# A fused Mamba block and gated MLP: first norm in transposed form, second norm's scaling on ScalarE

### Which function is being tuned?

```python
# x is (32, 256, 128): 32 sequences of 256 rows, all float32
def mamba(x):
    x_ssm, z = split(x @ W_in.T, 2)                      # 256 channels each
    x_ssm = silu(causal_conv4(x_ssm) + conv_b)
    proj = x_ssm @ W_x.T
    B, C = proj[..., :16], proj[..., 16:32]
    dt = softplus(proj[..., -1:] * W_dt[:, 0] + b_dt)
    # for each of 256 channels and 16 states, along time:
    h = exp(dt * A) * h + (x_ssm * dt) * B
    y = sum_over_states(h * C) + x_ssm * D_param
    return (y * silu(z)) @ W_out.T

def ffn(x):                                              # 128 -> 512 -> 512 -> 512 -> 128
    h = silu(x @ w1.T * s1) * (x @ w2.T * s2)
    h = gelu(h @ h1.T * sh1)
    h = gelu(h @ h2.T * sh2)
    return h @ w3.T * s3

x = layernorm(x + mamba(x))                              # the first norm
x = layernorm(x + ffn(x))                                # the second norm
```

### Which lines change?

The output projection now lands transposed (model dimension on partitions, 512 columns). ScalarE squares it in one instruction, TensorE sums the squares over the partitions by a matmul with ones, ScalarE forms Ln and Exp (-1/2), and VectorE multiplies straight into x1T at step 6 instead of 5; the four transposes, the copy of x1T and GpSimd's power for the first norm go. z's second half has a bank of its own (G0) from block 3 on, and its matmul and copy come earlier. The second norm's scaling goes from VectorE to four ScalarE instructions in the rounds that have a scan. GpSimd's product of step 15 stands ahead of its taps; ScalarE's second filling of X stands at step 2 instead of 3; the table with Ln and Exp is loaded ahead after the two gelus of step 1; the last quarter of the last MLP layer comes late in round 15 as well.

```diff
+        def bank_z(b, c):
+            return G0 if c == 1 and b > 2 else G2
-        BOUT, BX1, BW3 = Y1, Y1, G0
+        BOUT, BVAR, BW3 = Y1, G2, G0
...
# GpSimd
-                    if v == 3 and back:
-                        rsqrt(var1, ve1, rs1, s_var1, F + 1, s_rs1, 2 * F + 2)
...
-                    if v == 15 and intake and back:
-                        for i in range(POOL_TAPS):
-                            add_tap0(I, i)
...
                     if scan:
                         output_term(j, v)
+                    if v == 15 and intake and back:
+                        for i in range(POOL_TAPS):
+                            add_tap0(I, i)
...
# ScalarE
+            def scale_rows(b):
+                act.wait_ge(s_rs2, 2 * b + 2)
+                for t in range(NT):
+                    last = nc.scalar.activation(yo[:, t, :], tile_of(BW3, t), ACT.Copy, scale=rs2[:, t:t + 1])
+                last.then_inc(s_yo, 1)
...
                     if v == 9 and scan and not front:
+                        scale_rows(T)
                         fill_X(j, 2)
...
                         copy_rows(A)
+                        if tail:
+                            scale_rows(T)
                         softplus_lines(A, 0)
...
-                    if v == 3 and scan and j > 0:
+                    if v == 2 and scan and j > 0:
                         fill_X(j, 1)
...
                     if v == 3 and back:
                         act.wait_ge(s_op, F + 1)
-                        variances(x1, lambda t: tile_of(BOUT, t), var1, range(NT), s_var1)
+                        nc.scalar.activation(xn[:], BOUT, ACT.Square, scale=DM ** -0.5).then_inc(s_sq, 1)
...
                             gelu(g2, BH2[2], s_h2, s_g2, T, 2, 1)
+                            act.preload_act_table_set("natural_log_exp_and_others")
...
+                    if v == (3 if tail else 4) and back and front:
+                        copy_z(A, 1)
...
                     if v == 5 and back:
-                        act.wait_ge(s_x1t, F + 1)
-                        nc.scalar.activation(x1T[:, F % 2, :], BX1, ACT.Copy).then_inc(s_x1c, 1)
...
+                        act.wait_ge(s_var1, F + 1)
+                        nc.scalar.activation(xn[:], BVAR, ACT.Ln, bias=eps[:, 0:1]).then_inc(s_ln1, 1)
+                        act.wait_ge(s_ln1, F + 1)
+                        nc.scalar.activation(xn[:], xn[:], ACT.Exp, scale=-0.5).then_inc(s_rs1, 1)
...
# VectorE
+            def norm1(b):
+                dve.wait_ge(s_rs1, b + 1)
+                nc.vector.tensor_tensor(x1T[:, b % 2, :], BOUT, xn[:], ALU.mult).then_inc(s_x1, 1)
...
-                        if v == 5 and back:
-                            scaled(x1, BOUT, rs1, s_rs1, 2 * F + 2).then_inc(s_x1, 1)
...
-                        if v == 9 and tail:
-                            scaled(yo, BW3, rs2, s_rs2, 2 * T + 2).then_inc(s_yo, 1)
+                        if v == 6 and back:
+                            norm1(F)
...
# TensorE
-                for t in range(NT):
-                    nc.tensor.matmul(tile_of(BOUT, t), tile_of(xres[:], t), cent[:], start=(t == 0), stop=False, skip_group_check=True)
-                for t in range(NT):
-                    for c in range(NC):
-                        last = nc.tensor.matmul(tile_of(BOUT, t), tile_of(gT[:, c, :], t), wout_sb[:, c, :],
-                                                start=False, stop=(c == NC - 1), skip_group_check=True)
+                nc.tensor.matmul(BOUT, cent[:], xres[:], start=True, stop=False)
+                for c in range(NC):
+                    last = nc.tensor.matmul(BOUT, wout_sb[:, c, :], gT[:, c, :], start=False, stop=(c == NC - 1))
                 last.then_inc(s_op, 1)
...
+            def sum_squares(b):
+                pe.wait_ge(s_sq, b + 1)
+                nc.tensor.matmul(BVAR, ones[:].to_broadcast([P, P]), xn[:], start=True, stop=True).then_inc(s_var1, 1)
...
+                    if v == 3 and tail and front:
+                        pe.wait_ge(s_g2, 4 * T + 3)
+                        z_proj(A, 1)
                     if v == 3 and tail:
                         pe.wait_ge(s_g2, 4 * T + 1)
                         hidden(BH2[3], h2_sb, 3, g1, s_g1, s_h2, T)
...
                     if v == 4 and back:
-                        turn_x1(F)
+                        if front:
+                            pe.wait_ge(s_zc, 2 * A + 2)
+                        else:
+                            pe.wait_ge(s_g2, 4 * T + 2)
+                        pe.wait_ge(s_one, 1)
+                        sum_squares(F)
...
                     if v == 6 and back:
-                        pe.wait_ge(s_x1c, F + 1)
-                        if front:
-                            pe.wait_ge(s_zc, 2 * A + 2)
+                        pe.wait_ge(s_x1, F + 1)
```

More of the change, by code:

```diff
@@ L109, in build @@
         gT = sb("gT", [P, NC, TB])
-        x1 = sb("x1", [P, NT, DM])
-        wout_raw = x1[:].rearrange("p a b -> p (a b)")[:, 0:DI]
-        diagD = x1[:].rearrange("p (a c) b -> p a c b", a=2)[:, 1, :, :]
+        xn, ones = sb("xn", [P, TB]), sb("ones", [P, 1])
+        wout_raw = xn[:, 0:DI]
+        diagD = xn[:, DI:].rearrange("p (c b) -> p c b", c=NC)
         rep_sb = gT[:, 1, 0:PARITIES * P].rearrange("p (e m) -> p e m", e=PARITIES)
@@ L128, in build @@
         w3_raw = hid[:, 3, :]
-        var1, ve1, rs1 = sb("var1", [P, NT]), sb("ve1", [P, NT]), sb("rs1", [P, NT])
         var2, ve2, rs2 = sb("var2", [P, NT]), sb("ve2", [P, NT]), sb("rs2", [P, NT])
@@ L144, in build @@
         s_warm = sem("s_warm")
+        s_one = sem("s_one")
         s_zero, s_aexp, s_aneg = sem("s_zero"), sem("s_aexp"), sem("s_aneg")
@@ L168, in build @@
         s_gate, s_op = sem("s_gate"), sem("s_op")
-        s_var1, s_rs1, s_x1, s_x1t, s_x1c = sem("s_var1"), sem("s_rs1"), sem("s_x1"), sem("s_x1t"), sem("s_x1c")
+        s_sq, s_var1, s_ln1, s_rs1, s_x1 = sem("s_sq"), sem("s_var1"), sem("s_ln1"), sem("s_rs1"), sem("s_x1")
         s_ga, s_sg, s_up, s_upc, s_hid = sem("s_ga"), sem("s_sg"), sem("s_up"), sem("s_upc"), sem("s_hid")
@@ L197, in build @@
         BROWS, BDT = G1, G2
-        BZ = G2
-        BOUT, BX1, BW3 = Y1, Y1, G0
+        def bank_z(b, c):
+            return G0 if c == 1 and b > 2 else G2
+        BOUT, BVAR, BW3 = Y1, G2, G0
         BGATE = (G2, G1, Y1, G2)
@@ L205, in build @@
         BH1_2 = (GY[:, 0:2, :], GY[:, 2:4, :])
-        BH2_2 = GY[:, 1:3, :]
+        BH2_2 = (GY[:, 1:3, :],)
         BLAST = (U[0][:], U[1][:], X[:], Y0)
@@ L443, in _ @@
             nc.gpsimd.memset(eps[:], EPS).then_inc(s_zero, 1)
+            nc.gpsimd.memset(ones[:], 1.0).then_inc(s_one, 1)
             pool.wait_ge(s_win, 16)
@@ L562, in copy_z @@
                 act.wait_ge(s_z, 2 * b + 1 + c)
-                nc.scalar.activation(zs[:, b % 2, c, :], BZ, ACT.Copy).then_inc(s_zc, 1)
+                nc.scalar.activation(zs[:, b % 2, c, :], bank_z(b, c), ACT.Copy).then_inc(s_zc, 1)
             def silu_z(b):
@@ L715, in run @@
                         if scan:
-                            gelu(g2, flat(BH2_2), s_h2, s_g2, T, 0, 2)
+                            gelu(g2, flat(BH2_2[0]), s_h2, s_g2, T, 0, 2)
                             gelu(g2, BH2[2], s_h2, s_g2, T, 2, 1)
+                            act.preload_act_table_set("natural_log_exp_and_others")
                         else:
@@ L724, in run @@
                         copy_z(A, 0)
-                    if v == 4 and tail and not front:
-                        for m in ((3,) if scan else (2, 3)):
+                    if v == 4 and tail and not scan:
+                        for m in (2, 3):
                             gelu(g2, BH2[m], s_h2, s_g2, T, m, 1)
+                    if v == (3 if tail else 4) and back and front:
+                        copy_z(A, 1)
                     if v == 5 and front and not back:
@@ L731, in run @@
                         act.preload_act_table_set("natural_log_exp_and_others")
-                    if v == 5 and front:
+                    if v == 5 and front and not back:
                         copy_z(A, 1)
                     if v == 5 and back:
-                        act.wait_ge(s_x1t, F + 1)
-                        nc.scalar.activation(x1T[:, F % 2, :], BX1, ACT.Copy).then_inc(s_x1c, 1)
+                        if front and not tail:
+                            act.preload_act_table_set("natural_log_exp_and_others")
+                        if j == 1:
+                            act.wait_ge(s_zero, 3)
+                        act.wait_ge(s_var1, F + 1)
+                        nc.scalar.activation(xn[:], BVAR, ACT.Ln, bias=eps[:, 0:1]).then_inc(s_ln1, 1)
+                        act.wait_ge(s_ln1, F + 1)
+                        nc.scalar.activation(xn[:], xn[:], ACT.Exp, scale=-0.5).then_inc(s_rs1, 1)
                     if v == 6:
@@ L751, in run @@
```

(24 more changed lines are left out.)

### What does the profiler show before the change?

One profiled execution on the slowest core, in us unless ns is written; L12 is line 12 of the kernel. 1 busy time (PEld: TensorE's weight loads), 2 busy tenths in 40 slices (PEclk: granted clock), 3 DMA queues, 4 the chain that ended last, 5 costly groups with the idle time before them and its releaser, 6 DMA issues.

```text
span 1013.3 us, 13725 instructions
## 1 busy us (share of the span) xinstructions
PE 960.7 (95%) x3874; PEld 427.7 (42%) x3874; DVE 931.6 (92%) x1117; ACT 871.7 (86%) x1497; POOL 877.6 (87%) x529
## 2 busy tenths in 40 slices
PE   7947899999999999999999999999999999989998
PEld 3313335353444435344443535344443534434454
DVE  3799999999999999999999999999999999999500
ACT  5396899999999999999999999999999999987341
POOL 3588998989999898999999899999989899979420
PEclk9686999999999999999999999999999999999999
DMA  6969395794939497693949679493939769393000
GB/s 213 246 184 283 100 279 146 203 247 118 285 95 281 123 246 201 161 276 98 279 102 270 163 205 245 125 275 104 296 104 250 197 164 270 98 277 81 1 11 11
DMA packets 110718, 185.18 MB, mean 183 GB/s; under 512 B 12977, under 2 KB 23729, under 8 KB 110641
## 3 DMA queue, kind: packets, MB, share of 16 engines
q1 hardware_dynamic: 110112, 183.98, 68.6%
q10 hardware_dynamic: 528, 0.32, 0.1%
HBM read 162.23 MB, written 22.02 MB: 182 GB/s over the span
## 4 chain that ended last, share of the span: by engine, by line
issue 44%; DVE 41%; PE 10%; POOL 3%; ACT 1%; DVEq 0%; DMA 0%; POOLq 0%; ACTq 0%
DVE hb L865 21%; DVE U L854 16%; PE GY L951 6%; POOL pb L407 2%; DVE gT L805 1%; DVE conv L794 1%; DVE x L810 1%; PE GY L942 1%; PE GY L1008 1%; PE GY L898 1%; ACT dA L515 0%; DMA win_sb<-win_d 0%; PE GY L983 0%; PE GY L958 0%; PE GY L955 0%
## 5 line engine op out<-in xcount | busy, mean ns | idle before, releaser
L407 POOL TENSOR_TENSOR pb<-hb,crep 128x1024 f32<-128x1024 f32 x256 | 602.1, 2367 | 34.8 <-DVE hb L865 30.6
L865 DVE TENSOR_TENSOR_SCAN hb<-dA,U 128x512 f32<-128x512 f32 x512 | 594.3, 1203 | 0.0
L515 ACT ACTIVATE dA<-dtr,negA 128x510 f32<-128x510 f32 x500 | 325.8, 716 | 16.7 <-DVE hb L865 15.1
L854 DVE TENSOR_TENSOR U<-X,xdr 128x512 f32<-128x512 f32 x500 | 318.3, 683 | 0.0
L951 PE MATMUL GY<-g,h_sb 128*128 128x512 f32 x512 | 234.2, 601 | 0.0
L951 PE MATMUL GY<-hid,h_sb 128*128 128x512 f32 x512 | 228.3, 599 | 1.7 <-ACT dts L583 1.0
L951 PEld LDWEIGHTS GY<-g,h_sb 128*128 128x128 f32 x512 | 93.5, 190 | 138.2 <-issue 138.2
L951 PEld LDWEIGHTS GY<-hid,h_sb 128*128 128x128 f32 x512 | 93.8, 190 | 136.5 <-issue 123.0
L942 PE MATMUL GY<-pb,sel_sb 128*32 128x512 f32 x1024 | 138.7, 614 | 11.6 <-POOL pb L407 11.6
L469 POOL TENSOR_TENSOR hid<-hid,g 128x512 f32<-128x512 f32 x64 | 80.6, 1273 | 8.7 <-ACT g L764 8.4
L958 PE MATMUL GY<-x1T,w_sb 128*128 128x512 f32 x128 | 68.2, 614 | 2.0 <-ACT hid L760 1.7
(11 more groups left out here) (135 smaller groups left out, 1068.0 us busy)
## 6 DMA issues: line engine op xcount, KB each, us to landing
dtr<-scr_dt SPq DMA_DIRECT2D x252, 256.0 KB, 8.0
xdr<-scr_xd SPq DMA_DIRECT2D x252, 256.0 KB, 7.7
brep<-scr_rows SPq DMA_DIRECT2D x32, 256.0 KB, 6.6
crep<-scr_rows SPq DMA_DIRECT2D x32, 256.0 KB, 9.1
scr_dt<-dts SPq DMA_DIRECT2D x32, 256.0 KB, 4.9
scr_xd<-xds SPq DMA_DIRECT2D x32, 256.0 KB, 5.1
xres<-xT_d SPq DMA_DIRECT2D x16, 256.0 KB, 9.6
xT_sb<-xT_d SPq DMA_DIRECT2D x15, 256.0 KB, 4.6
```

The lines of the kernel that those rows point to most:

```text
L407: nc.gpsimd.tensor_tensor(pb[:, qs:qs + 2, :], hb[:, hs:hs + 2, :], crep[:, b % 2, g:g + 1, :].to_broadcast([P, 2, TB]), ALU.mult).then_in ...
L515: nc.scalar.activation(halves(dA[:, decay_slot(b, u), :])[:, :, 1:SEQ], halves(BREP[q] if by_product(b, k) else dtr[:, slot, q, :])[:, :, ...
L854: nc.vector.tensor_tensor(U[i][:], X[:], xdr[:, slot, q + i, :], ALU.mult).then_inc(s_u, 1)
L865: nc.vector.tensor_tensor_scan(hb[:, 2 * (v % H_PAIRS) + i, :], dA[:, decay_slot(j, u), :], U[i][:], 0.0, ALU.mult, ALU.add).then_inc(s_h, 1)
```

### How fast was the old version?

| | |
|---|---|
| time, median of 3 (lowest to highest) | 1017.27 us (1015.03 to 1018.2) |
| the profiled execution's own time | 1015.19 us |
| its span | 1013.3 us |
| busy share TensorE / VectorE / ScalarE / GpSimd | 95% / 92% / 86% / 87% |
| granted TensorE clock, mean | 0.98 |

### What was expected?

VectorE was taken to bound the middle blocks and TensorE the tail; 1017.3 us less 7.0 (0.5 in each of 14 blocks) plus 0.2 in the tail gave 1010.5 us, range 1006.5 to 1016.5.

### Faster or slower?

About level: a run takes 0.23% less time than it did.

The changed kernel takes 1013.06 us (median of 11 runs, 1012.34 to 1015.86) against 1016.9 us (11 runs, 1013.2 to 1018.2) for the kernel before in the same session. The ratio is 0.9977, 95% interval [0.9966, 0.9988]; the ratio of the two medians, 0.9962, lies outside it. The change gains about a quarter of a per cent by the ratio, 0.4% by the medians.

A forecast was written before the change was run, and what follows sets the result against it.

The forecast's parts named there:

- VectorE sets the pace in the middle: In the middle blocks VectorE was taken as pacer, busy 57.98 us of a 58.00 us window, against TensorE's 57.29.
- the second norm's scaling costs it 0.59 us per block: In the 14 blocks with both scan and tail, this scaling leaves VectorE: 0.59 us each, 8.3 us in all.
- the gain in the middle: In each of 14 blocks 0.5 us was to be gained, 7 us in all, with TensorE almost keeping up.
- ScalarE's work: Per block, four scaled copies, Ln and Exp come, four squares and a copy go: about even, against 3 us of room.
- in the tail, which TensorE alone sets, the extra matmul costs some 0.2 us: At the program's end TensorE alone was taken to set the time, and the added matmul to cost some 0.2 us.
- The strongest way to the other side: TensorE without room: later multiply plus added matmul lengthen each of 15 blocks by 0.6 us, 1026 us; slower had chance 0.14.

### Why was the prediction wrong?

- **What it got right.** VectorE sets the pace in the middle, and the second norm's scaling costs it 0.59 us per block. With the scaling put back on VectorE alone, the round grew from 57.12 to 57.72 us, and the whole kernel took 1015.11 us, not measurably different from the kernel before (ratio 0.999, interval 0.9978 to 1.0001). 1010.5 us was forecast and 1013.06 measured, inside the range; but the gain forecast was 6.8 us, and 2.2 us (span) to 3.8 us (medians) came. That the time was missed by no more is in part luck: the middle gained more than was said, the end lost far more.
- **Sized too low: the gain in the middle.** The prediction let each of 14 blocks gain only 0.5 us, lest TensorE fall short. TensorE kept up: rounds went from 57.84 to 57.12 us, 0.72 each, since VectorE also no longer waits some 0.1 us for GpSimd's power. VectorE was 9.29 us ahead by the middle of round 15, not 7, although it had been 0.66 us behind in round 1. ScalarE's work did not stay about even, as was estimated: its busy time rose from 871.7 to 887.3 us, about 1 us per block. In the middle there was room for it.
- **The step that failed: "in the tail, which TensorE alone sets, the extra matmul costs some 0.2 us".** In rounds 15 and 16 TensorE lost 6.5 us of a lead of 8.69. (VectorE's other 0.6, round 15's own scaling, comes behind the work that TensorE waits for there.) The prediction charged the end with TensorE's own matmuls and left out whom TensorE waits for. The moved scaling is the wait: TensorE's first hidden layer must wait until the scaled rows have left its bank, and in round 15 ScalarE had them queued behind a table load, four decays and the start of a sum.
- **The main cause of the small gain**, then, is this one place, 5.5 us of the 6.5: 2.42 us of TensorE idle, and behind it a stretch at half clock, with which 24 matmul records took 13.57 us instead of 10.57. With the copies of round 15 moved ahead of the decays and nothing else, the kernel took 1009.04 us, 0.7% below the kernel before, which is the size of gain that was forecast. With the wait left in and three unused matmuls put into it, the records took 10.46 us and the kernel 1010.53 us, so idle TensorE time, not the added work, lost the clock.
- **A smaller part: 0.85 us in round 16.** About 0.2 of it is the new matmul, as forecast: TensorE's lead was 3.20 us at the output projection (955.25 after, 958.45 before) and 2.99 behind the sum of squares (962.19 and 965.18). The rest is a table load. Ln and Exp loaded a table each, 1.28 us apiece, on a chain that ran 0.48 us past TensorE's other work there. One table named ahead took away the second load, and the gate matmul then followed the last layer at once, worth about 0.65 us in the one execution taken. The Trainium skill, "ScalarE: Activation LUTs", section "What ACT_TABLE_LOAD costs", puts the load at about 1283 ns and a drain of about 1380 ns on top; the trace agrees with the load and shows no such drain (Ln ends at 964.14, Exp starts at 965.44).
- **The strongest way to the other side**, TensorE without room and 1026 us, did not occur: in the middle its idle time fell to 0.15 us in 57.5, but VectorE still never waited.

### What carries over to other kernels?

Work moved off the pacing engine was worth its full price in every round but the last ones. It is so only as long as its new place in the receiver's queue is early enough for whoever waits for the result; check this in each variant of the round, the last ones above all, where the surrounding work differs and another engine sets the end. Where TensorE is the end's pacer, a short idle can cost twice, as here: the wait of 2.42 us, and 3.0 us more in the slower matmuls after it. So look at the granted clock of the stretch before putting a loss down to more work. A table load that the steady rounds have hidden or shared can come back in the rounds that lack it.

### What did the runs show of the hardware that had not been expected?

Behind 2.42 us of TensorE idle (and 1.75 us shortly before) the granted clock was 0.50, the lower level, 1.2 GHz, from 922 to 928 us, long enough to stretch 10.5 us of matmuls to 13.57; with work in the idle time it stayed at 2.4 GHz. A wait of 1.89 us, a little earlier in the same round, was followed by a lower clock in one profile out of five. In the kernel before, TensorE idled 3.22 us in one piece in that round (up to 912.29), longer than either, and the clock stayed at 1.00. So the length of one wait did not decide it here. The Trainium skill, "TensorE: Matmul & The Clock Gate", section "What's actually happening", says that the clock follows how busy the array has been recently and knows two levels; the runs agree on both, and they show that a wait of the same length may or may not trip it.
